# Return addresses written by POOL ahead of every two sends, and row numbers copied one column at a time ahead of each result transfer

### What is the reference?

```python
# x: [8192, 64]; E = 8 experts, H = 682 hidden, top 2
logits = x @ router_w.T
p = softmax(logits); gates, experts = top_k(p, 2); gates /= gates.sum(-1)
for each token n, for k in (0, 1):
    e = experts[n, k]
    y = (silu(x[n] @ w1[e].T) * (x[n] @ w3[e].T)) @ w2[e].T
    out[n] += gates[n, k] * y
```

### What was edited?

Return addresses: DVE no longer writes those of k = 0 into the rows, chunk by chunk. Both sets are made once, as `return5[0]` and `return5[1]`, and POOL copies two columns of either into the rows ahead of every two sends, for k = 0 as for k = 1, and waits for its copy. Before, it copied four columns ahead of every four sends of k = 1 only. Row numbers: ahead of each result transfer POOL copies the one column that it uses from `IDS` to a new buffer `ROW5`, and waits for that copy; the wait for earlier transfers moves from the load of `IDS` to this place.

```diff
@@ send5
                 if k == 1:
-                    ns = slice(8 * c + 4 * q, 8 * c + 4 * q + 4)
                     pool.wait_ge(*when(f"sent_0_{q}", 16 * 4 * (c + 1)))
-                    nc.gpsimd.tensor_copy(dest5[:, ns], later5[:, ns]).then_inc(S("dest5_later"), 1)
-                    pool.wait_ge(*when("dest5_later", 2 * c + q + 1))
-                for n in range(8 * c + 4 * q, 8 * c + 4 * q + 4):
-                    pool.indirect_dma_start(
-                        slots_d, bass.IndirectOffsetOnAxis(ap=index[:, k, n:n + 1], axis=0),
-                        rows5[:, n * RW:(n + 1) * RW], None).then_inc(S(f"sent_{k}_{q}"), 16)
+                for j in range(2):
+                    first = 8 * c + 4 * q + 2 * j
+                    nc.gpsimd.tensor_copy(dest5[:, first:first + 2], return5[k][:, first:first + 2]) \
+                        .then_inc(S("dest5"), 1)
+                    pool.wait_ge(*when("dest5", 8 * c + 4 * k + 2 * q + j + 1))
+                    for n in (first, first + 1):
+                        pool.indirect_dma_start(
+                            slots_d, bass.IndirectOffsetOnAxis(ap=index[:, k, n:n + 1], axis=0),
+                            rows5[:, n * RW:(n + 1) * RW], None).then_inc(S(f"sent_{k}_{q}"), 16)
@@ ids5
-                if t >= 4:
-                    pool.wait_ge(*when(f"resulted_{t % 2}", 16 * SUB * (t // 2 - 1)))
@@ results5
                 for i in subs:
+                    if t >= 2:
+                        pool.wait_ge(*when(f"resulted_{t % 2}", 16 * SUB * (t // 2)))
+                    nc.gpsimd.tensor_copy(ROW5[t % 2][:, i:i + 1], IDS[t % 4][:, i:i + 1]).then_inc(S("row5"), 1)
+                    pool.wait_ge(*when("row5", SUB * t + i + 1))
                     pool.indirect_dma_start(
-                        results_d, bass.IndirectOffsetOnAxis(ap=IDS[t % 4][:, i:i + 1], axis=0),
+                        results_d, bass.IndirectOffsetOnAxis(ap=ROW5[t % 2][:, i:i + 1], axis=0),
                         Y5[t % 2][:, i, :], None).then_inc(S(f"resulted_{t % 2}"), 16)
@@ low5_rows
                 dve.wait_ge(*chunk("rows5_high", c))
-                link(nc.vector.tensor_copy(dest5[:, 8 * c:8 * c + 8], dest5f[:, 8 * c:8 * c + 8]))
```

More of the change, by code:

```diff
@@ L450, in network @@
         dest5 = T2X[:, :].bitcast(U32).rearrange("p (n v) -> p n v", v=RW // 2)[:, :, C]
-        later5 = small[:, 600:664].bitcast(U32)
-        dest5f = small[:, 664:728]
+        return5 = [small[:, 600 + 64 * i:664 + 64 * i].bitcast(U32) for i in range(2)]
+        dest5f = small[:, 448:512]
         T2P = [T2X[:, RW * 4 * c:RW * 4 * c + CHUNK] for c in range(NCH)]
@@ L468, in network @@
         IDS = [small[:, 856 + SUB * i:856 + SUB * i + SUB].bitcast(U32) for i in range(4)]
+        ROW5 = [small[:, 936 + SUB * i:936 + SUB * i + SUB].bitcast(U32) for i in range(2)]
         G5 = [t.rearrange("p (n c) -> p n c", c=C) for t in (A[:, :], X[:, :])]
@@ L680, in send5 @@
                 if k == 1:
-                    ns = slice(8 * c + 4 * q, 8 * c + 4 * q + 4)
                     pool.wait_ge(*when(f"sent_0_{q}", 16 * 4 * (c + 1)))
-                    nc.gpsimd.tensor_copy(dest5[:, ns], later5[:, ns]).then_inc(S("dest5_later"), 1)
-                    pool.wait_ge(*when("dest5_later", 2 * c + q + 1))
-                for n in range(8 * c + 4 * q, 8 * c + 4 * q + 4):
-                    pool.indirect_dma_start(
-                        slots_d, bass.IndirectOffsetOnAxis(ap=index[:, k, n:n + 1], axis=0),
-                        rows5[:, n * RW:(n + 1) * RW], None).then_inc(S(f"sent_{k}_{q}"), 16)
-            pool.wait_ge(*when("dest5", 2))
+                for j in range(2):
[7 more added lines that the diff above has]
+                            rows5[:, n * RW:(n + 1) * RW], None).then_inc(S(f"sent_{k}_{q}"), 16)
+            pool.wait_ge(*when("return5", 2))
             for c in range(NCH):
@@ L1133, in _ @@
             link(nc.vector.tensor_scalar(dest5f, mats[:, M["iota"], 0:64], vec("row0"), None, ALU.add))
-            nc.vector.tensor_scalar(later5, dest5f, float(2 * P * TILES), None, ALU.add).then_inc(S("dest5"), 1)
-            nc.vector.tensor_copy(max5, base5[0]).then_inc(S("dest5"), 1)
+            nc.vector.tensor_copy(return5[0], dest5f).then_inc(S("return5"), 1)
+            nc.vector.tensor_scalar(return5[1], dest5f, float(2 * P * TILES), None, ALU.add).then_inc(S("return5"), 1)
+            link(nc.vector.tensor_copy(max5, base5[0]))
             def a4_vector(c):
```

### What does the profiler show before the change?

How to read it: one execution, slowest core, us unless ns; L and a number is a source line. 1 busy time by engine, 2 the same in 40 slices (tenths; PEclk the granted TensorE clock), 3 DMA queues, 4 the chain that set the end, 5 groups by cost and what they waited for, 6 DMA issues and landing times.

```text
span 1179.4 us, 21611 instructions
## 1 busy us (share of the span) xinstructions
PE 936.8 (79%) x6752; PEld 567.9 (48%) x6752; DVE 814.4 (69%) x1680; ACT 696.5 (59%) x1287; POOL 646.6 (55%) x723
## 2 busy tenths in 40 slices
PE   5859999968996879477778876205999999999960
PEld 3435555533446836133345544103677767766740
DVE  7975766668856533766857887403788888887848
ACT  1815555535462285667857664004888888888850
POOL 3935555523778300300403777773777777777766
PEclk9959999989998699689989999557999999999985
DMA  5000000010004100000100000100111111111105
GB/s 210 1 1 1 2 2 1 2 68 0 1 24 132 36 1 0 1 1 2 54 26 11 26 27 26 63 26 26 31 35 31 36 31 36 31 37 30 37 25 207
DMA packets 24321, 39.37 MB, mean 33 GB/s; under 512 B 6212, under 2 KB 14168, under 8 KB 23960
## 3 DMA queue, kind: packets, MB, share of 16 engines
q1 hardware_dynamic: 15128, 28.62, 7.5%
q0 software_dynamic: 9088, 9.39, 2.5%
HBM read 24.52 MB, written 13.47 MB: 32 GB/s over the span
## 4 chain that ended last, share of the span: by engine, by line
PE 34%; POOL 29%; DVE 15%; issue 14%; ACT 6%; DMA 1%; SPq 0%; POOLq 0%; DVEq 0%; ACTq 0%
POOL results L709 11%; POOL slots L686 10%; POOL stage L721 7%; PE bank L1732 6%; PE bank L1743 2%; PE bank L1734 2%; PE bank L1808 2%; PE bank L1757 2%; PE bank L1938 1%; DVE T L807 1%; PE bank L1821 1%; PE bank L1961 1%; PE bank L1856 1%; PE bank L1760 1%; ACT T L326 1%
## 5 line engine op out<-in xcount | busy, mean ns | idle before, releaser
L2175 PE MATMUL bank<-stage,big 128*114 128x512 f16 x936 | 242.9, 382 | 1.2 <-ACT stage L1632 1.0
L1339 DVE TENSOR_TENSOR T<-bank,T 114x512 f32<-114x512 f32 x234 | 161.5, 690 | 115.6 <-ACT T L1655 114.7
L709 POOL DMA_INDIRECT results<-stage,small x156 | 153.1, 981 | 37.7 <-issue 37.4
L686 POOL DMA_INDIRECT slots<-T,index x128 | 125.0, 977 | 81.1 <-DVE index L1250 42.8
L1655 ACT ACTIVATE T<-bank 114x512 f32<-114x512 f32 x234 | 139.7, 597 | 40.6 <-PE bank L2175 40.6
L2155 PEld LDWEIGHTS bank<-l2w,stage 114*128 114x128 f16 x1872 | 121.3, 98 | 56.5 <-issue 17.7
L2155 PE MATMUL bank<-l2w,stage 114*128 x1872 | 144.0, 220 | 2.5 <-DVE stage L1349 1.3
L1638 ACT ACTIVATE stage<-T 114x512 f16<-114x512 f32 x234 | 145.5, 622 | 0.2 <-DVE T L1339 0.2
L2175 PEld LDWEIGHTS bank<-stage,big 128*114 x936 | 107.9, 131 | 46.3 <-issue 8.6
L721 POOL TENSOR_TENSOR stage<-T,stage 114x512 f16<-114x512 f32 x78 | 90.1, 1155 | 49.7 <-ACT stage L1638 49.7
L1349 DVE TENSOR_TENSOR stage<-T,stage 114x512 f16<-114x512 f32 x156 | 106.7, 684 | 0.0
(11 more groups left out here) (386 smaller groups left out, 2016.5 us busy)
## 6 DMA issues: line engine op xcount, KB each, us to landing
stage<-slots SPq DMA_DIRECT2D x39, 130.0 KB, 2.1
stage<-in_w1l SPq DMA_DIRECT2D x8, 342.0 KB
stage<-in_w3l SPq DMA_DIRECT2D x8, 342.0 KB
results<-stage,small POOLq DMA_INDIRECT x156, 2.2
T<-in_xw SPq DMA_DIRECT2D x4, 512.0 KB, 5.7
X<-in_xi SPq DMA_DIRECT2D x1, 2048.0 KB, 14.0
slots<-T,index POOLq DMA_INDIRECT x128, 2.2
A<-results SPq DMA_DIRECT2D x4, 512.0 KB, 6.8
```

The lines of the kernel that those rows point to most:

```text
L686: pool.indirect_dma_start(slots_d, bass.IndirectOffsetOnAxis(ap=index[:, k, n:n + 1], axis=0), rows5[:, n * RW:(n + 1) * RW], None).then_i ...
L709: pool.indirect_dma_start(results_d, bass.IndirectOffsetOnAxis(ap=IDS[t % 4][:, i:i + 1], axis=0), Y5[t % 2][:, i, :], None).then_inc(S(f" ...
L1339: nc.vector.tensor_tensor(H5[q], bank[3 + q][0:HB, :], S5[q], ALU.mult).then_inc(S("hid5"), 1)
L2175: mm = nc.tensor.matmul(bank[q + 3 * (v // 2)][0:HB, :], big16[:, bass.ds(e * (4 * HID3) + (v * HID3 + k * HB), HB)], XT[s], start=(v % 2 ...
```

### What were the times without the change?

| | before |
|---|---|
| median of three runs | 1183.6 us |
| profiled execution, its own time | 1181.44 us |
| its span | 1179.4 us |
| PE busy | 936.8 us (79%) |
| DVE busy | 814.4 us (69%) |
| ACT busy | 696.5 us (59%) |
| POOL busy | 646.6 us (55%) |
| sends (L686), 128 | 125.0 us busy, 977 ns each |
| result transfers (L709), 156 | 153.1 us busy, 981 ns each |
| POOL's low halves (L721), 78 | 90.1 us busy, 1155 ns each |
| the chain that ended last | PE 34%, POOL 29%, DVE 15%, issue 14% |

### What was expected?

POOL's serial sends were taken to bound the first stage, and POOL's low halves reaching PE late to lengthen the tiles: 1183.6 + 8.6 + 10 = 1202, shaded to 1201 us, range 1190 to 1211.

### Faster or slower?

New time over old: 1.0367, so slower.

The changed kernel takes 1227.5 us (median of eight runs, 1223.8 to 1229.2) where the kernel before, run beside it, takes 1183.9 us: a ratio of 1.0367 with a 95% interval of 1.0351 to 1.0384, or 43.7 us more. The profiled execution took 1230.07 us, its span is 1228.0 us.

The account below looks back on a forecast made before the run.

Parts of the forecast that it names:

- Sends: First stage: toward its end everything waits for POOL's sends; 48 more return-address copies of 0.18 us add 8.6 us.
- Price of a copy in the tiles: Second stage: a copy adds 0.32 us ahead of a pair's first transfer, 0.18 ahead of the second; 1.0 us a tile.
- Slack of the tiles: Tiles: POOL idles 1.0 us each; the 0.24 us side overruns by 0.26; PE loses 0.2 to 0.3, 10 us total.
- The strongest way to the other side: Both stages: narrow copies vanish in the 0.30 us transfer gap, DVE's copy leaves; about 1182 us (within 0.3%: chance 0.07).
- shade the sum: Whole kernel: 1202 us lowered to 1201 because the new copies move one or two numbers where the measured ones move four.

### Why was the prediction wrong: POOL's copies ran into DVE's subtraction?

The kernel became 43.7 us slower (1183.9 to 1227.5 us, ratio 1.0367, 1.0351 to 1.0384). The forecast was slower too, but 1201 us, with a range of 1190 to 1211.

**The main cause.** Most of the loss, 34.4 us, comes from the single copies of row numbers in the expert tiles: with them alone the kernel took 1217.2 us against 1182.9. And most of that is not the copies' own work. In each tile POOL and DVE both make low halves (the remainder f32 minus f16 of a block of hidden units). DVE's low half, a subtraction of two SBUF tensors, and POOL's instructions hold each other up. It begins at the first result transfer: the copy puts it behind the start of DVE's low half, and it takes 1.36 us instead of 1.00. That makes POOL late. From then on its own low half runs into DVE's, which waits for it (0.97 us instead of 0.68); and POOL's next copy waits for DVE's in turn, so that it takes 0.66 us instead of 0.20. With the same copies, and DVE's subtraction replaced by an instruction of the same length that reads one SBUF tensor, the kernel took 1188.5 us against 1186.6 (ratio 1.0014), and the copies 191 ns instead of 423. The replacement alone, without the copies, changed nothing (1184.1 us, ratio 1.0004). So of about 34 us some 2 to 4 are the copies' (1.9 by these times, 3.6 by the length of the expert stage in the two traces, 350.2 and 346.6 us) and the rest is the hold.

**Sends: right in kind, a little small.** Said was that in the sends everything waits for POOL, and that 48 more copies of 0.18 us cost 8.6 us. The return addresses alone took 1194.7 us against 1182.9, 11.9 us more, and between first and last send the traces of that kernel and of the changed one are 8.9 and 10.1 us longer. Most of the 64 copies cost the distance that was read; ten of them take over 0.25 us (0.63 the longest), and each of the ten ends 0.04 us after a DVE instruction with two SBUF inputs. What of the 11.9 us goes beyond 8.9 stays open.

**Price of a copy in the tiles: this step failed.** The 0.48 us between two transfers with a copy between them was read in the sends, and applied behind a low half as an increase of 0.32 us. There it was 0.73 us (0.89 where it was 0.16). With the other copy's 0.18 us that makes 2 x 0.91 = 1.82 us a tile, less about 1.0 us of slack: 0.8 us, and 9.15 - 8.37 = 0.78 us was measured. Over 39 tiles this is 30 us and not 10; a few uneven tiles (the longest 10.69 us, before 8.87) bring the stage to 33.6 us more. The forecast looked at POOL's row by itself and never asked which DVE instruction a later POOL would meet. The profile before had the clue (start us, duration us, instruction):

```profile
672.14 0.74 DVE L1143 SCALAR_TENSOR_TENSOR T<-T,vecs,A 128x512 f32<-128x512 f32 x1
672.20 0.73 POOL L683 COPY T<-small 128x4 uint32<-128x4 uint32 x1
...
900.53 1.00 POOL L709 DMA_INDIRECT results<-stage,small  x1 [0.16 <-issue]
900.56 0.69 DVE L1349 TENSOR_TENSOR stage<-T,stage 114x512 f16<-114x512 f32 x1
...
1064.10 0.86 DVE L1349 TENSOR_TENSOR stage<-T,stage 114x512 f16<-114x512 f32 x1
...
1064.57 1.25 POOL L709 DMA_INDIRECT results<-stage,small  x1 [0.17 <-issue]
```

Three of the 16 copies in the sends were held already, the longest for 0.73 us, and each ended 0.04 us after a DVE instruction with two SBUF inputs. In the tiles DVE's low half usually started 0.19 us behind the end of POOL's (900.56 and 900.37 us) and 0.03 to 0.04 us behind the start of the transfer. Once in 156 it met POOL's low half: it took 0.86 us, and the transfer 1.25. They missed each other narrowly, so a short delay of POOL made them meet.

**Slack of the tiles: the sum was right, the loss drawn from it was not.** Said was that POOL had 1.0 us of idle time in a tile, 0.24 us ahead of one low half and 0.75 ahead of the other, that the copies overrun the smaller side by 0.26 us, and that PE, kept waiting for the late low half, loses 0.2 to 0.3 us a tile, 10 us in all. With the hold removed the four copies fitted into the slack: 8.36 to 8.38 us a tile with them, 8.37 without. One side had about 0.2 us left and the other none, so the sides share their slack and the overrun brings next to nothing. The 10 us of the forecast stood for a loss that did not come, and the loss that came had a cause it did not name. Had the time fallen inside the range, that would have been luck. In the changed kernel PE did wait for POOL's low halves, 30.5 us in all where it had waited 1.2, but because the hold had used up POOL's idle time and POOL set the pace.

**The strongest way to the other side** (narrow copies vanish in the gap of 0.30 us between transfers, about 1182 us) did not come: a copy two columns wide takes 0.19 to 0.20 us, as one of four does, and the distance stays 0.47 us. Width was also no reason to shade the sum.

Where a copy stands counts for little. With the first copy of each pair ahead of the low half it took 0.19 us, but the kernel still took 1210.4 us: the transfer behind the low half now started while DVE's subtraction ran, and took 1.27 us instead of 1.00. With one SBUF input on DVE's side that kernel took 1186.8 us, and the transfer 1.00 us.

The Trainium skill, SBUF — State Buffer, section "SBUF: two separate sides", says that VectorE and GpSimd share a port pair by "an exclusive lock, not a bandwidth split", and counts a VectorE operation with two SBUF inputs among those that take it, against a GpSimd operation that reads SBUF. The traces agree: POOL copies of 0.35, 0.44 and 0.66 us end 0.03 to 0.05 us after such a DVE instruction. The one-input substitute took 674 to 679 ns in every execution; in the two kernels that have it and the copies, the four copies that started beside it took 0.19 to 0.20 us, and the 187 transfers that did took 0.96 to 1.01.

### What carries over to other kernels?

Ahead of adding a small POOL instruction, look at what DVE runs at the place where POOL will be then, not where it is now: against a DVE instruction with two SBUF inputs a copy of 0.2 us took 0.66 us, and an indirect transfer 1.27 us instead of 1.00. Slack is only slack as long as the delay stays clear of such an instruction; two that miss each other by 0.2 us can lock into step once one is late. Such a hold is seen in the ends: a DVE instruction that grows, and a POOL copy that ends within 0.05 us of it, point to it. A test is to swap in a DVE instruction of the same length with one SBUF input, and to swap it alone in the kernel before as a control.

### What was not expected of the hardware?

The indirect transfer that POOL issues is held up too, not just POOL's arithmetic. With the copies ahead of POOL's low half, 73 of the 156 transfers started while DVE's two-input subtraction was running, with 0.39 us of it left or more, and took 1.26 us or more instead of 1.00. Where two copies a tile stood behind the low halves, transfers with 0.28 us left took 1.14 to 1.16 us, and those with 0.16 us left or less took 0.97 to 1.00. The held ones end 0.83 to 0.89 us after DVE's instruction. Those that start ahead of such an instruction take 1.00 us (905.37 us after, with DVE's low half from 905.61). So the wait lies in the first 0.15 us or so of a transfer; that it is the reading of its row numbers from SBUF is a guess that no run tests. The Trainium skill, SBUF — State Buffer, section "SBUF: two separate sides", tells of descriptors of POOL's transfers being shut out by VectorE operations in a 2-port mode. No run here tests such a mode; what the runs show is that a plain subtraction of an f32 and an f16 tensor, both in SBUF, delays such a transfer as well.

A POOL copy has hardly any price by size here: 128x1, 128x2 and 128x4 numbers all take 0.18 to 0.21 us, and 0.28 us more until a transfer that waits for it starts.
